# Attention and expert kernel: other banks and orders in the steps, and a last stage with roots on ScalarE

### What does this kernel compute?

```python
x = x + _layernorm(_attn(_layernorm(x)))      # q, k = elu(.) + 1 + 1e-4, causal sums of k*v and of k
x = x + _layernorm(_moe(_layernorm(x)))

def _moe(xf):
    shared = new_gelu(xf @ Wfc_s + bfc_s) @ Wproj_s + bproj_s
    topk_p, topk_i = top_k(softmax(xf @ Wr), 2)          # then normalised to sum 1
    for e in range(8):
        h = new_gelu(xf @ Wfc[e] + bfc[e]) @ Wproj[e] + bproj[e]
        routed = routed + h * gate[:, e:e + 1]
    return shared + routed
```

### Which lines change?

In the steps, the value projection goes to the bank `bV[1]` (before: `bA`, once ScalarE had read q from it), and ScalarE reads v before k. The constant `FEAT_EPS` is added to k by a matmul into the bank (before: by a pass of ScalarE). The shared expert's first layer alternates between two banks (before: one). The router's logits come ahead of that layer, the ranks ahead of its last projection, and the matmul that makes the low part of x ahead of the last part of the output projection.

In the last stage, the results are loaded in five pieces for the first two groups (before: four for the first). Three banks are zeroed (before: seven); the four GELUs go first and all copies of shared outputs after them (before: in turns). The root of the variance is ScalarE's `Sqrt`, with reciprocal and shift on VectorE (before: `pow` and two products on GpSimd). GpSimd adds the residual of groups 0 to 5; VectorE normalises group 7 and adds the residuals of 7 and 6 (before: VectorE added all). The last three blocks are stored by halves (before: two).

```diff
@@ steps, ScalarE
                 a.activation(r_qk[:, 0], bA[:], ACT.Relu, bias=bq_scaled[:],
                              scale=E ** -0.5).then_inc(s["q_read"], 1)
+                v_rows(st, again)
                 act.wait_ge(s["k_mm"], st + 1)
...
-            def k_plus_eps(st):
-                act.wait_ge(s["k_read"], st + 1)
-                a.activation(r_qk[:, 1], r_qk[:, 1], ACT.Copy, bias=FEAT_EPS).then_inc(s["k_eps"], 1)
@@ steps, TensorE
                 if again:
-                    pe.wait_ge(s["q_read"], st + 1)
-                    t.matmul(bA[:], w3[:, 2 * D:3 * D], xn_t[:], start=True, stop=True).then_inc(s["v_mm"], 1)
+                    if from_on(st, 3):
+                        pe.wait_ge(s["gelu_done"], CH * (st - 2))
+                    t.matmul(bV[1][:], w3[:, 2 * D:3 * D], xn_t[:], start=True, stop=True).then_inc(s["v_mm"], 1)
...
+            def k_plus_eps(st):
+                pe.wait_ge(s["qk_ready"], 2 * st + 1)
+                t.matmul(bK[:], ones3[:], feat3[:].broadcast_to([P, STEP]), start=False, stop=True,
+                         skip_group_check=True).then_inc(s["k_eps"], 1)
...
                     pe.wait_ge(s["xt2_ready"], i - 1)
+                    logits(i)
                     proj_bias(i - 2)
...
-                    fc(i - 2, 0, ga)
-                    logits(i)
-                    fc(i - 2, 1, ga)
+                    fc(i - 2, 0, ga, pair_h[0])
+                    pe.wait_ge(s["v_ready"], i + 1)
+                    fc(i - 2, 1, ga, pair_h[1])
                     proj(i - 2, 0)
...
                 out_part(i, 1)
+                if nxt:
+                    k_plus_eps(i + 1)
...
                 out_part(i, 2)
-                if tail and not nxt:
+                if tail:
                     rest_of_x(i)
                 out_part(i, 3)
-                if tail and nxt:
-                    rest_of_x(i)
@@ last stage
-            for c in range(CH):
-                gelus(NS - 1, c, c + 1, late_h)
-                shared_in(CLEAR_ORDER[c])
-            for g in CLEAR_ORDER[CH:]:
+            gelus(NS - 1, 0, CH, late_h)
+            for g in range(NS - 1):
                 shared_in(g)
+            def deviation(g):
+                act.wait_ge(s["fin_mv"], g + 1)
+                a.activation(ve[:, g % 3], mv[:, g % 3, :, 1], ACT.Sqrt, bias=ln_eps[:, 0:1]
+                             ).then_inc(s["fin_root"], 1)
...
+            for g in range(NS):
+                final_stats(g)
+                final_mean(g)
+                if g != 1:
+                    final_root(max(g - 1, 0))
+                    final_shift(max(g - 1, 0))
+            g, m = NS - 1, (NS - 1) % 3
+            final_root(g)
+            dve.wait_ge(s["fin_own"], NS)
+            for j in range(TILES):
+                ins = v.tensor_scalar(SH[:, TILES * g + j], fin_bank[g][:, j * D:(j + 1) * D], mv[:, m, j, 0:1],
+                                      rstd[:, m, j:j + 1], ALU.subtract, ALU.mult)
```

More of the change, by code:

```diff
@@ L95, in sandwich_kernel @@
         eps3 = sb("eps3", [P, 1], BF16)
+        feat3 = sb("feat3", [P, 1], BF16)
         neg_ident = sb("neg_ident", [P, P], F32R)
@@ L231, in sandwich_kernel @@
         PER_Y = Y[0].shape[1]
-        SPLIT = 1
+        SPLIT = 2
+        PIECES = [(0, 1), (1, 1), (2, 2), (4, 2), (6, 2)]
+        HALVED = 3
         bT = bank("bT", [P, STEP])
@@ L255, in sandwich_kernel @@
         blk_y = [bO, bS]
-        half_bank = [blk_y[(NB - 2) % 2], blk_y[(NB - 1) % 2]]
+        half_bank = [blk_y[(NB - HALVED) % 2], blk_y[(NB - HALVED + 1) % 2]]
         def y_bank(b, m):
@@ L263, in sandwich_kernel @@
         late_h = [bH, bV[1], bV[0], bB]
-        CLEAR_ORDER = [0, 6, 3, 2, 1, 4, 5]
+        ZEROED = [0, 4, 5]
+        pair_h = [bH, bV[1], bH, bV[1]]
         spread_h = [bH, bV[0], bV[1], bB]
@@ L279, in sandwich_kernel @@
             half_mm2 half_yr diag_ready
-            gate_exp gate_w fin_zero fin_sh fin_sum fin_st fin_mv fin_ve fin_pow fin_shift fin_n fin_done out_stored""".split()
+            gate_exp gate_w fin_zero fin_sh fin_sum fin_st fin_mv fin_root fin_own fin_shift fin_n fin_last fin_done out_stored""".split()
         s = {n: sem(n) for n in names}
@@ L286, in sandwich_kernel @@
         vr_in = [sem(f"vr_in{n}") for n in range(E // 2)]
-        y_in = [sem(f"y_in{n}") for n in range(NS)]
-        y_part = [sem(f"y_part{n}") for n in range(TILES)]
+        y_in = {n: sem(f"y_in{n}") for n in range(SPLIT, NS)}
+        y_part = [sem(f"y_part{n}") for n in range(len(PIECES))]
         block = ctx.enter_context(nc.Block())
@@ L333, in from_on, with store @@
             return not isinstance(b, int) or b >= first
-        def store(sp, g):
-            sp.wait_ge(s["fin_done"], g + 1)
+        def store(sp, g, done, count):
+            sp.wait_ge(s[done], count)
             sp.dma_start(out_rows[g * STEP:(g + 1) * STEP, :].rearrange("(t p) d -> p t d", p=P),
@@ L437, in _ @@
                 sp.wait_ge(blk_scat[n], 32 * ((NB - n + NBUF - 1) // NBUF))
[L438 to L443, removed]
+            for n, (j, k) in enumerate(PIECES):
+                g, a, b = j // TILES, j % TILES, j % TILES + k
+                sp.dma_start(Y[g // PER_Y][:, g % PER_Y, a:b].rearrange("p t k d -> p t (k d)"),
+                             results[2 * j * P:2 * (j + k) * P, :].rearrange("(t p k) d -> p t (k d)", p=P, k=2)
+                             ).then_inc(y_part[n], 16)
             for g in range(SPLIT, NS):
@@ L447, in _ @@
                              .rearrange("(t p k) d -> p t (k d)", p=P, k=2)).then_inc(y_in[g], 16)
[L448 to L455, removed]
+            for g in range(NS - 2):
+                store(sp, g, "fin_done", g + 1)
+            store(sp, NS - 1, "fin_last", 1)
+            store(sp, NS - 2, "fin_last", 2)
+            sp.wait_ge(s["out_stored"], 16 * NS)
         @block.gpsimd
@@ L471, in _ @@
             g.memset(eps3[:], 0.0)
+            g.memset(feat3[:], 0.0)
             g.memset(chosen_acc[:], 0.0)
@@ L574, in _ @@
                 bias_part_done(g.memset(eps3[row, :], bf16_parts(DEN_EPS)[n]))
+                bias_part_done(g.memset(feat3[row, :], bf16_parts(FEAT_EPS)[n]))
                 bias_part_done(g.tensor_copy(bias_part[n][:], bias_f))
@@ L675, in scatter_block @@
                     scatters(NS + 1, 0, 2 * TILES)
-                last = isinstance(b, int) and b >= NB - 2
+                last = isinstance(b, int) and b >= NB - HALVED
                 if last:
-                    pool.wait_ge(s["half_yr"], b - NB + 3)
+                    pool.wait_ge(s["half_yr"], b + 1 - NB + HALVED)
                 else:
@@ L690, in _, with residual @@
             over_blocks(pool, scatter_block)
[L692 to L702, removed]
+            def residual(g, first, last):
+                a, b = TILES * g + first, TILES * g + last
+                g_pool.tensor_tensor(SH[:, a:b], SH[:, a:b], X[:, a:b], ALU.add).then_inc(s["fin_done"], 1)
+            g_pool = g
+            for n in range(NS - 2):
+                pool.wait_ge(s["fin_n"], n + 1)
+                residual(n, 0, TILES)
         @block.scalar
@@ L794, in v_rows @@
                     act.wait_ge(s["kv_prod"], E // 2 * st)
-                a.activation(vr[:, 0], (bA if again else bH)[:], ACT.Identity, bias=bv_col).then_inc(s["v_ready"], 1)
-            def k_plus_eps(st):
-                act.wait_ge(s["k_read"], st + 1)
-                a.activation(r_qk[:, 1], r_qk[:, 1], ACT.Copy, bias=FEAT_EPS).then_inc(s["k_eps"], 1)
+                a.activation(vr[:, 0], (bV[1] if again else bH)[:], ACT.Identity, bias=bv_col).then_inc(s["v_ready"], 1)
             def first_maps():
@@ L890, in iteration @@
                     rest_of_x(i)
-                    gelus(i - 2, 0, 1)
                     act.wait_ge(s["lg_done"], i - 1)
@@ L896, in iteration @@
                                  ).then_inc(s["lg_read"], 1)
-                    gelus(i - 2, 1, 3)
+                    gelus(i - 2, 0, 3, pair_h)
                 elif routed:
                     rest_of_x(i)
-                    gelus(i - 2, 0, 3)
+                    gelus(i - 2, 0, 3, pair_h)
                 if tail:
@@ L910, in iteration @@
                 if routed:
-                    gelus(i - 2, 3, 4)
+                    gelus(i - 2, 3, 4, pair_h)
                 if nxt:
@@ L922, in iteration @@
                     qk_maps(i + 1, True)
-                    v_rows(i + 1, True)
-                    k_plus_eps(i + 1)
                 if isinstance(i, int) and i == 0:
@@ L976, in shared_in @@
             def shared_in(g):
-                act.wait_ge(s["fin_zero"], CLEAR_ORDER.index(g) + 1)
+                if g in ZEROED:
+                    act.wait_ge(s["fin_zero"], ZEROED.index(g) + 1)
+                else:
+                    act.wait_ge(s["gelu_done"], CH * NS)
                 a.activation(fin_bank[g][:], SH[:, TILES * g:TILES * (g + 1)].rearrange("p t d -> p (t d)"),
```

(96 more changed lines are left out.)

### Where does the old version spend its time?

The page is one execution under the profiler, slowest core; times in us unless marked ns, Lnnn a source line. Parts: engine busy times, 40 slices in busy tenths (PEclk is TensorE's granted clock), DMA queues, the critical chain, the costliest instruction groups (busy, mean ns, idle before and its releaser), DMA issues.

```text
span 412.8 us, 8663 instructions
## 1 busy us (share of the span) xinstructions
PE 344.5 (83%) x2548; PEld 300.7 (73%) x2548; DVE 302.2 (73%) x724; ACT 265.2 (64%) x666; POOL 254.2 (62%) x360
## 2 busy tenths in 40 slices
PE   5649299798697895986988789999999999999970
PEld 2327268487486683874868689998999999997970
DVE  5599998988979979889799537775566666661392
ACT  4759374957958759579473787666566666653572
POOL 6940381773865838748537576777666666665281
PEclk9959779899999999999999989999999999999995
DMA  7553977155073340611601787999898888811963
GB/s 209 157 147 110 204 164 196 32 171 163 21 242 69 106 123 6 188 35 40 189 2 38 238 268 238 228 289 266 275 291 263 247 250 246 260 58 46 326 193 94
DMA packets 53509, 69.03 MB, mean 167 GB/s; under 512 B 6365, under 2 KB 37386, under 8 KB 53482
## 3 DMA queue, kind: packets, MB, share of 16 engines
q1 hardware_dynamic: 48644, 59.11, 49.8%
q0 software_dynamic: 4544, 9.35, 6.8%
q10 hardware_dynamic: 294, 0.26, 0.3%
HBM read 40.06 MB, written 18.15 MB: 141 GB/s over the span
## 4 chain that ended last, share of the span: by engine, by line
PE 50%; ACT 17%; issue 8%; SPq 7%; DVE 6%; POOL 6%; DMA 5%; ACTq 1%; POOLq 0%; DVEq 0%
PE bO L1099 10%; PE bO L1285 7%; PE bS L1285 6%; DMA xb<-expert_lists 3%; ACT shared L738 2%; POOL expert_lists L597 2%; ACT shared L723 2%; DVE KV L1429 2%; PE bA L1042 2%; ACT shared L769 2%; ACT L837 2%; PE bA L1079 2%; PE bT L1021 2%; PE bV L1261 2%; PE bV L1262 2%
## 5 line engine op out<-in xcount | busy, mean ns | idle before, releaser
L685 POOL DMA_INDIRECT expert_results<-yb,yrow x78 | 83.7, 1073 | 38.0 <-DVE yb L1754 22.3
L597 POOL DMA_INDIRECT expert_lists<-rows,pos x64 | 69.3, 1082 | 18.8 <-issue 18.5
L1429 DVE TENSOR_TENSOR_SCAN KV<-bS,KV 128x1024 f32<-128x1024 bf16 x32 | 72.5, 2266 | 0.0
L1099 PEld LDWEIGHTS bO<-wout_rot,Z 128*128 128x128 f32 x512 | 59.1, 192 | 5.3 <-issue 2.3
L1099 PE MATMUL bO<-wout_rot,Z 128*128 128x128 f32 x512 | 60.2, 276 | 2.0 <-DVE Z L1439 1.1
L1746 DVE COPY yrow<-xb 128x2 int32<-128x2 int32 x39 | 10.6, 273 | 45.1 <-PE bO L1285 23.7
L1423 DVE TENSOR_TENSOR KV<-bV,vr 128x1024 f32<-128x1024 f32 x32 | 38.7, 1214 | 4.9 <-DMA vr<-vr 4.9
L1079 PEld LDWEIGHTS bA<-w2s_sb,hs 128*128 128x128 f32 x256 | 32.3, 191 | 4.1 <-ACT hs L837 2.1
L1079 PE MATMUL bA<-w2s_sb,hs 128*128 128x128 f32 x256 | 34.1, 278 | 0.4 <-ACT hs L837 0.4
L960 ACT ACTIVATE hs<-bV,KV 128x256 f32<-128x256 f32 x56 | 22.0, 478 | 19.2 <-PE bV L1262 19.2
L837 ACT ACTIVATE hs<-bH,bias_cols 128x512 f32<-128x512 f32 x26 | 17.8, 686 | 21.9 <-PE bH L1074 18.6
(11 more groups left out here) (359 smaller groups left out, 988.3 us busy)
## 6 DMA issues: line engine op xcount, KB each, us to landing
KV<-packed_weights SPq DMA_DIRECT2D x21, 578.0 KB, 4.6
Z<-packed_weights SPq DMA_DIRECT2D x18, 578.0 KB, 5.0
xb<-expert_lists SPq DMA_DIRECT2D x39, 129.0 KB
vr<-vr SPq DMA_DIRECT2D x16, 224.0 KB, 2.9
vr<-vr SPq DMA_DIRECT2D x16, 192.0 KB, 2.6
vr<-vr SPq DMA_DIRECT2D x16, 160.0 KB
vr<-vr SPq DMA_DIRECT2D x16, 128.0 KB
packed_weights<-in_L_ffn_Wfc SPq DMA_DIRECT2D x8, 256.0 KB, 5.2
```

The costliest lines, as they stand in the source:

```text
L597: g.indirect_dma_start(out=lists, out_offset=bass.IndirectOffsetOnAxis(ap=pos[:, m:m + 1], axis=0), in_=rows[:, m // TILES, m % TILES, :], ...
L685: g.indirect_dma_start(out=results, out_offset=bass.IndirectOffsetOnAxis(ap=yrow[n][:, c], axis=0), in_=yb[n][:, c, :], in_offset=None).th ...
L1099: ins = t.matmul(bO[:, j * D:(j + 1) * D], Z[:, d, j * P:(j + 1) * P], wout_rot[:, d], start=False, stop=True, skip_group_check=True)
L1429: v.tensor_tensor_scan(w, ps_keep, w, 0.0, ALU.mult, ALU.add).then_inc(s["kv_sum"], 1)
```

### How long did it take before?

| what | us |
|---|---|
| time, median of 3 runs (lowest to highest) | 413.62 (413.25 to 414.09) |
| the profiled execution's own time | 414.61 |
| its span in the profile | 412.8 |
| PE busy | 344.5 (83% of the span) |
| DVE busy | 302.2 (73%) |
| ACT busy | 265.2 (64%) |
| POOL busy | 254.2 (62%) |
| one step of the loop (from one `L1133` on PE to the next, 118.96 to 146.20) | 27.2 |
| first matmul of the last stage (`L1334`) starts | 385.53 |
| last residual on DVE (`L1782`) ends | 406.77 |

### What happened to the run time?

Faster: a run takes 3.1% less time than it did.

The changed kernel takes 401.65 us (400.21 to 406.60, 4 runs) against 413.86 us for the kernel before in the same comparison; the ratio is 0.9688, with a 95% interval of 0.9647 to 0.9730. That is 12.2 us less. One of the four executions, that of 406.60 us, was disturbed and is left out of the ratio.

What follows compares the result with a forecast made beforehand. The prediction took VectorE, working nearly without a pause, to bound the steps, and GpSimd's roots to set the last stage's pace before the change. It summed 413.6 - 6.6 (steps) - 3.0 (last stage) = 404.0 us, range 400.0 to 409.0.

Steps and rivals of the forecast that it cites:

- the term of the steps: Loop steps: half of VectorE's 2.2 us of waits saved, 1.1 us in each of six routing steps, 6.6 us.
- VectorE's waits for logits and rotated values: Loop steps: over about four steps, 5.4 us for logits and 3.3 us for rotated values, 2.2 us a step.
- PE's for ScalarE to read q: Loop steps: PE waited 5.6 us over about four steps, 1.4 us a step, before it could project v.
- The strongest way to a slower kernel: Steps: PE waits for k's first map, output projections queue; with later GELU, 1 us more a step, about 417 us; slower 0.04.
- The later GELU: Loop steps: the GELU behind the logits starts some 0.4 us later against the output projection's end.
- The last stage, forecast 3.0 us: Last stage: last residual at 402.9 us, 3.9 us earlier, taken as 3.0 us.
- An earlier first sum: Last stage: without two 0.60 us copies and with fewer banks zeroed, PE begins its sums about 1.3 us earlier.
- PE's sums at an unchanged pace: Last stage: PE's pace should hold, so PE is done at 398.7 us instead of 399.99.
- The work behind PE: Last stage, after PE's sums: statistics and root about 1.8 us, normalising and two residuals about 2.4 us, ending at 402.9.
- The allowance of 0.9 us: Last stage: 3.9 us cut to 3.0 for a last store twice as large and VectorE's small operations meeting GpSimd's residuals.

### Why was the prediction right, and where a term was off?

Forecast were 404.0 us (400 to 409) and a faster kernel; measured were 401.65 us. The direction and both sources, the steps of the loop and the last stage, were right. The step of the prediction that was off is the term of the steps: 6.6 us were forecast and 9.0 measured, and it was counted from the wrong wait.

**The main cause** is that a step of the loop fell from 27.24 to 25.65 us because the value projection v has its own bank in PSUM and is read ahead of k. With this alone put back, everything else changed, a step took 27.24 us again and the kernel 409.55 us against 413.22 before, about what the last stage gives. Before, PE waited until ScalarE had read q before it could project v, and all of the output projection (7.1 us) stood behind that. With v free, only its second half (3.6 us) is on the chain of waits, behind ScalarE's maps and second norm.

**The steps, forecast 6.6 us, measured 9.0.** The forecast took half of VectorE's waits for logits and rotated values, 1.1 us in each of six steps. The measured step gained 1.6 us. Counted from the end of each step's output projection, five intervals gave 8.0 us and the last one 1.3 us, while the first of these ends came 0.3 us later than before. The size was off because the count was made on VectorE, while the chain that set the step ran through PE and ScalarE and touched VectorE nowhere. The larger of VectorE's two waits, 1.35 us a step for the logits, was slack in the kernel before. With the logits and the low part of x put back to their old places in the changed kernel, VectorE waited 1.7 us a step for the logits and a step took 25.52 us, no longer than with the new orders. The wait that counted, PE's for ScalarE to read q, was named in the forecast but not priced; it was read as 1.4 us a step, and is 1.85 us in three of the four steps looked at and absent in the fourth, where q's and k's projections ran at a lower clock.

**v and the rest work together.** On the kernel before, v alone shortened a step by 0.69 us; the other parts without v by nothing (27.24 us, where 0.45 us gained ahead of q's projection were lost again to two matmuls that PE does behind it); together they give 1.59. Once v is out of the way the chain goes through ScalarE, and there a pass that adds k's constant counts: with it put back on ScalarE a step was 1.56 us longer, 0.6 us of it the pass and 0.9 us PE's clock. With one bank in place of two for the shared expert's first layer a step was 0.67 us longer at full clock. Such parts can't be priced one by one from the kernel before and added: the single losses, 1.59 us for v, 0.67 and 1.56 us, sum to 3.8 us, of a gain of 1.59.

**The strongest way to a slower kernel**, PE holding k's constant behind the output projection, was a real order of work. With v put back, VectorE waited up to 2.30 us a step for that matmul; even there the chain ran through PE, which had no wait in this stretch, and the matmul itself cost 0.21 us. With v early, PE has done the first half in time, and VectorE's wait was 0.2 us in total over four steps.

**The later GELU.** Forecast was a first GELU some 0.4 us later against the end of the output projection. It started at 118.69 us against an end at 116.27, 2.4 us, where it was 2.2 us before (121.38 and 119.20). So it came later, by 0.2 us. That was more than made up: the second GELU followed at once where it had waited 1.0 us, and the third, through which the chain goes, started 6.1 us behind the output projection, where it was 6.5. The table load ahead of the first GELU takes 1.28 us in every step of every trace here. The Trainium skill, "ScalarE: Activation LUTs", section "What ACT_TABLE_LOAD costs", gives the same 1283 ns for the load but adds a drain of about 1380 ns to every switch; here the copy of the logits ends at 117.38, the load runs 117.40 to 118.68 and the GELU starts at 118.69, so no drain is seen, and the measurement decides.

**The last stage, forecast 3.0 us, measured 3.1** (3.3 as the difference of the kernels with and without it). That the sum came out so close is in part luck, as its terms missed both ways. An earlier first sum was forecast at 1.3 us and measured at 1.8. PE's sums at an unchanged pace were missed by 0.8 us, since PE now waits for the loads of results ahead of the third group. The work behind PE, which took 6.78 us and was forecast to take 4.2 us, took 4.61. The allowance of 0.9 us that was taken off for a larger last store and for VectorE meeting GpSimd's residuals roughly equals the wait for the loads, but the store was not a reason: from the last residual to the end of the span it took 6.0 us before and 6.1 us after. Whether VectorE lost time to GpSimd is open: one of its small operations on the chain took 0.60 us beside a residual of GpSimd, where the others of its kind took 0.16 us, two of them beside a residual too.

### What carries over to other kernels?

Price a change on the chain that sets the period, not on the waits of the engine with the most busy time: here the largest wait of VectorE was slack, and a wait of PE for a bank's reader, 1.85 us in a step, held 7 us of matmuls behind it. A bank shared by two results ties the second to the first one's reader; give the result that others wait for its own bank, and read it first. Moving work off an engine whose chain is not the limit gains nothing and may add work to another engine's program order: with v as before, taking k's constant off ScalarE and the low part of x forward put 0.45 us more on PE's part of the chain. Look again at where the chain runs after each part, as the parts' worth isn't additive. In the changed kernel a second chain is close: with only the order of the logits and of the low part different, the chain of a step went down VectorE, and the step took 25.52 us against 25.65.

### What did the runs show of the hardware?

PE's granted clock differed between kernels whose work differs little. In the changed kernel it stayed at 1.00, the 2.4 GHz level, in all steps of the loop shown. With 0.6 us more on ScalarE ahead of k's map, it fell in five steps of six, behind a stretch in which PE worked 1.93 of 3 us and then waited 1.72 us, and q's and k's projections ran for the most part at the 1.2 GHz level (a granted clock of 0.50 in the 1.71 us before v's). That cost 0.9 us a step, more than the pass itself. In three other variants it fell in one or two steps, which then took about 1.15 us longer than their neighbours: 26.7 us against 25.5, 26.8 against 25.7 and 27.5 against 26.3. In the kernel before it fell in the first step too, with q's and k's projections at 1.82 and 1.91 us, and that step took no longer than the others (27.04 us): PE waited 1.85 us behind them in the other steps, and not in this one.

The changed kernel's own stretch, taken as far ahead of q's projection as the one above, is no busier and no idler, 1.93 of 3 us with the same wait of 1.72 us:

```profile
125.82:128.82 3.00, 1.93 (x14) 1.39 (x12) 2.77 (x4) 2.83 (x9) 2.89 (x5) 1.00 0.00 0
```

So the trace tells that the clock fell, not why in this kernel and not in that one. The Trainium skill, "TensorE: Matmul & The Clock Gate", section "What's actually happening", has a gate that halves the array's clock by how busy PE has been. The traces agree with the two levels, and show besides that kernels with the same work and the same pause just ahead can fall on either side.
